# Graph network on one core: first tiles made inside the product, weight split moved and spread, bias additions removed

## The diff under test

The products are written out block by block, and beside their last blocks ScalarE and VectorE make the first tiles of the next aggregation: four (and the first steps of a fifth) for a GAT, five for a GCN. The last aggregation of layer 0 has no such product ahead of it and starts as before. The weight pieces are handled at listed steps of the aggregation (`ALONG_STEPS`, `ACROSS_STEPS`, counted over chunks) and no longer in chunk 0 alone, and their low parts are subtracted on VectorE. The additions of a bias row to the residual on GpSimd are gone. The bias of layer 0 is what its sum buffer in DRAM is filled with, in place of zeros; that of layer 2 enters h by a two-row matmul ahead of each accumulation of the product (attention weights add up to one); those of the GCN layers 1 and 3 come as two more partitions of the last count tile, which hold sqrt(degree) in high and low part, against two rows of h that hold the bias. A GCN aggregation no longer waits for low tiles outside the branch that uses them, and its matmuls are 384 columns wide where half of them had 386. The PE banks of the last product blocks are moved, so that an aggregation starts before the last two of them are read.

```diff
-TURN_AT = 8
+TURN_AT = {"gat": 5, "gcn": 6}
+MADE = {"gat": RING - 1, "gcn": RING}
+ALONG_STEPS = {"gat": (5, 7, 9, 12, 22, 32), "gcn": (4, 6, 9, 19, 29, 39)}
+ACROSS_STEPS = {"gat": (5, 7, 9, 18, 20, 27), "gcn": (4, 6, 8, 10, 12, 14)}
+LOAD_AT, LOAD_LATER = 4, 5
 SUM_BANKS, SUM_W = 4, D + 2
 MASK_PARTS = ((0, 2), (2, 5), (5, T))
...
+            return {LOAD_AT: (0, 1), **{steps[k - 2] + LOAD_LATER: (k,) for k in range(2, KD)}}
+
+        def to_make(then, t):
+
+            return t - RING if then[0] == "gcn" and RING <= t < T else None
...
-        def product_bank(r):
-
-
-            return 6 - 2 * r
+        def product_bank(r, then):
+
+
+            return 4 + 2 * r if then[1] == TW else 6 - 2 * r
...
+                if kind == "gcn":
+                    for i in range(2):
+                        sp.dma_start(h_tall[i][P:P + 2, (T - 1) * HW:(T - 1) * HW + D].bitcast(F32),
+                                     bias_dram[i, layer - 1:layer, :].broadcast_to([2, D])).then_inc(bias_in, 16)
...
-                counts(n, 0, 0, BW, 0, hook_weights(n, following))
-                with sp.Fori(1, NC2) as c:
-                    counts(n, c, 1, BW, c * BW, lambda s: residual(c) if s == 8 else None)
+                loads = loads_at(ALONG_STEPS[kind], following)
+
+                def hook(c, s):
+                    load_weights(n, loads, following, c, s)
+                    if c and s == 8:
+                        residual(c)
+                    if kind == "gcn" and s == (RING if c == 0 else T - 1):
+                        sp.wait_ge(tile_used, n["tile"] + c * T + RING)
+                        sp.dma_start(p_tall[P:P + 2, (T - 1) % RING, 0:BW].bitcast(F32), root_dram[:, c * BW:(c + 1) * BW]).then_inc(root_in, 16)
+
+                for c in range(NC2):
+                    counts(n, c, 1, BW, c * BW, lambda s: hook(c, s))
...
-                    pool.dma_start(heads_dram[t], zeros[:]).then_inc(sum_added[t % 2], 16)
+                    pool.dma_start(heads_dram[t], sum_bias[:]).then_inc(sum_added[t % 2], 16)
...
-            def piece(n, name, hd, k):
-                pool.wait_ge(w_high, 2 * n["wp"] + k + 1)
-                nc.gpsimd.tensor_tensor(w_place(1, name, k), ws[:, k % 2, :], w_place(0, name, k).bitcast(F32),
-                                        ALU.subtract).then_inc(w_low, 1)
...
-                def residual(c):
-                    for r in range(2):
-                        pool.wait_ge(bias_in, 16 * (layer + 1))
-                        pool.wait_ge(res_in[r], 16 * (n["c2"] + c + 1))
-                        nc.gpsimd.tensor_tensor(ev[:P, 2 + r, :], ev[:P, 2 + r, :], bias_row[:],
-                                                ALU.add).then_inc(res_ready, 1)
...
+            def count_high(n, c, s, width):
+                act.wait_ge(c_ld[s % RING], 16 * (2 * (n["chunks"] + c) + s // RING + 1))
+                act.wait_ge(tile_used, n["tile"] + c * T + s + 1)
+                nc.scalar.activation(p_hi[:, s % RING, 0:width], c_in[:, s % RING, 0:width], ACT.Copy).then_inc(p_high, 1)
...
+                def beside_(t):
+                    if t == 1:
+                        if beside != "scores":
+                            later_rest()
+                        input_whole(act, n)
+                    if beside == "degree" and t == 5:
+                        row(x_row, 128, n, 0, (0, 1, 2))
+                    if beside == "scores" and t == 5:
+                        act.wait_ge(maxed, 2 * n["mp"] + T + 2)
+                        row(x_row, P, n, 1, (0, 1, 2))
+                    if beside == "scores" and t == 6:
+                        act.wait_ge(t_ready, n["gat"])
+                        row(y_row, P, n, 2, (0, 1, 2))
+                    if beside == "scores" and t == 7:
+                        for s in range(MADE["gat"]):
+                            exp(n, s, then[1])
+                    if beside == "scores" and t == 8:
+                        for s in range(MADE["gat"]):
+                            high(n, s, then[1])
+                    if to_make(then, t) is not None:
+                        count_high(n, 0, t - RING, then[1])
+
+                def last():
+                    if beside == "scores":
+                        exp(n, RING - 1, then[1])
+                    else:
+                        count_high(n, 0, RING - 1, then[1])
+                    finish(T - 1, 1)
+
+                blocks_by_one(lambda t, r: split_block(n, kb, t, r), finish, started, lambda t: beside_(t) if t < T - 1 else None, last=last)
...
+            def weight_piece(n, name, hd, k, junk=r_row):
+                if vectors_of(name, hd) is not None:
+                    piece(n, name, hd, k, junk)
+                dve.wait_ge(w_high, 2 * n["wp"] + k + 1)
+                nc.vector.tensor_tensor(w_place(1, name, k), ws[:, k % 2, :], w_place(0, name, k).bitcast(F32),
+                                        ALU.subtract).then_inc(w_low, 1)
...
+            def count_low(n, c, s, width):
+                dve.wait_ge(p_high, n["tile"] + c * T + s + 1)
+                nc.vector.tensor_tensor(p_lo[:, s % RING, 0:width], c_in[:, s % RING, 0:width],
+                                        p_hi[:, s % RING, 0:width].bitcast(F32), ALU.subtract).then_inc(p_low, 1)
...
+                def beside_(t):
+                    if beside == "scores":
+                        if t < T // 2:
+                            for r in range(2):
+                                masked_max(n, t, r)
+                        if t == T // 2 - 1:
+                            columns(dict(n, mp=n["mp"] + T // 2, step=n["step"] + 2))
+                        if t == 7:
+                            dve.wait_ge(row_ready, n["rows"] + 3)
+                            for s in range(MADE["gat"]):
+                                larger(n, s, then[1])
+                        if t == 8:
+                            for s in range(MADE["gat"]):
+                                count(n, s, then[1])
+                    if to_make(then, t) is not None:
+                        count_low(n, 0, t - RING, then[1])
+
+                def last():
+                    if beside == "scores":
+                        larger(n, RING - 1, then[1])
+                        for s in range(MADE["gat"]):
+                            low(n, s, then[1])
+                    else:
+                        count_low(n, 0, RING - 1, then[1])
+                    finish(T - 1, 1)
+
+                blocks_by_one(lambda t, r: split_block(n, kb, t, r), finish, started, lambda t: beside_(t) if t < T - 1 else None, last=last)
...
-                        dve.wait_ge(res_ready, b + 1)
+                        dve.wait_ge(res_in[r], 16 * (n["c2"] + c + 1))
...
+                pieces = pieces_at(ALONG_STEPS[kind], following)
+
+                def hook(c, s):
+                    if c and s == chunk_ends(kind) + 1:
+                        statistics(c - 1, 4 * ((c - 1) % 2))
+                    if c and s == chunk_ends(kind) + 3:
+                        normalised(c - 1)
+                    if s < T and c * T + s in pieces:
+                        weight_piece(n, *following, pieces[c * T + s])
+
+                for c in range(NC2):
+                    tiles(n, c, kind, BW, c * BW, False, lambda s: hook(c, s), made=0 if c or layer == 0 else MADE[kind])
...
-                    if r == 1:
+                    if product_bank(r, then) == 4:
                         pe.wait_ge(ev_scaled, n["f1"] + 1)
+                    if then == ("gat", BW):
+                        pe.wait_ge(bias_in, 48)
                     for j in range(banks):
+                        if then == ("gat", BW):
+                            pe.matmul(ps[:P, product_bank(r, then) + j, 0:bw],
+                                      h_view(h_hi, D)[0:2, 0, D:D + 1].broadcast_to([2, P]),
+                                      bias_pair[:, j * bw:(j + 1) * bw], start=True, stop=False)
                         for k in range(kb):
                             for m, (a, b) in enumerate(PASSES):
                                 o = k * width + j * bw
-                                last = pe.matmul(ps[:P, product_bank(r) + j, 0:bw],
+                                last = pe.matmul(ps[:P, product_bank(r, then) + j, 0:bw],
                                                  (ys_hi, ys_lo)[a][:, r, k, :], w[b][:, o:o + bw],
-                                                 start=(k == 0 and m == 0), stop=(k == kb - 1 and m == 2))
+                                                 start=(k == 0 and m == 0 and then != ("gat", BW)),
+                                                 stop=(k == kb - 1 and m == 2))
                     last.then_inc(gemm_done, 1)
...
-                banks_free(n)
+                banks_free(n, True)
 
                 low = low_passes() if kind == "gcn" else None
 
-                def chunk(c, bank, hook):
+                def chunk(c, bank, hook, first=False):
 
```

(69 more changed lines are left out.)

289 lines of the change are left out of this document (143 added, 146 removed).

## The program it belongs to

```python
# GAT convolution (bias b)
h = x @ W
e = exp(leaky_relu(a_s[src] + a_d[dst]) - max over the edges of dst)
alpha = e / segment_sum(e, dst)[dst]
out = segment_sum(alpha * h[src], dst) + b
# GCN convolution (bias b)
out = segment_sum(h[src] * dinv[src] * dinv[dst], dst) + b      # dinv = 1/sqrt(degree)
```

## Baseline

| | before |
|---|---|
| median of 3 runs | 2048.82 us (2046.35 to 2053.62) |
| profiled execution: time, span | 2043.68 us, 2041.9 us |
| PE busy | 1850.8 us (91%) x9905 |
| DVE busy | 1272.6 us (62%) x2242 |
| ACT busy | 775.9 us (38%) x1487 |
| POOL busy | 374.7 us (18%) x337 |
| mean granted TensorE clock | 0.963 of full speed |

### One profiled run, no edit

The page is one execution under the profiler, slowest core; times in us unless marked ns, Lnnn a source line. Parts: engine busy times, 40 slices in busy tenths (PEclk is TensorE's granted clock), DMA queues, the critical chain, the costliest instruction groups (busy, mean ns, idle before and its releaser), DMA issues. The chain is left out here.

```text
span 2041.9 us, 32762 instructions
## 1 busy us (share of the span) xinstructions
PE 1850.8 (91%) x9905; PEld 1691.2 (83%) x9905; DVE 1272.6 (62%) x2242; ACT 775.9 (38%) x1487; POOL 374.7 (18%) x337
## 2 busy tenths in 40 slices
PE   7999989999999999997988888978999888999986
PEld 5885789978988888986888886978979888989985
DVE  6876577669577767957773464557524875243345
ACT  1434245445444544633442222233312443233221
POOL 1000033114104312403111122024200311020012
PEclk9999899999999999998999899988999999999998
DMA  3653112711541261123222033121002222021032
GB/s 93 162 151 102 61 31 69 151 39 39 113 111 34 71 146 42 51 104 103 87 71 85 27 107 101 56 62 42 27 14 79 86 82 81 0 71 40 2 100 92
DMA packets 105470, 152.47 MB, mean 75 GB/s; under 512 B 46373, under 2 KB 69065, under 8 KB 104587
## 3 DMA queue, kind: packets, MB, share of 16 engines
q1 hardware_dynamic: 96875, 119.61, 19.6%
q0 software_dynamic: 8480, 31.49, 7.1%
HBM read 113.34 MB, written 37.74 MB: 74 GB/s over the span
## 5 line engine op out<-in xcount | busy, mean ns | idle before, releaser
L2245 PE MATMUL ps<-p_hi,h_hi 125*128 125x418 f32 x840 | 286.0, 369 | 50.9 <-ACT p_hi L1193 17.8
L2245 PE MATMUL ps<-p_hi,h_lo 125*128 125x418 f32 x840 | 278.2, 360 | 0.0
L2312 PE MATMUL ps<-h_hi,p_hi 125*125 125x384 f32 (+1 forms) x800 | 204.2, 358 | 59.1 <-DVE p_lo L1733 51.9
L2245 PE MATMUL ps<-p_lo,h_hi 125*128 125x418 f32 x660 | 237.2, 359 | 0.0
L2187 PE MATMUL ps<-w_hi,ys_hi 128*125 128x384 f32 x600 | 207.6, 346 | 18.2 <-ACT ys_hi L1055 9.1
L2245 PEld LDWEIGHTS ps<-p_hi,h_hi 125*128 125x128 f32 x840 | 162.5, 194 | 69.2 <-DVE p_lo L1733 17.9
L2312 PEld LDWEIGHTS ps<-h_hi,p_hi 125*125 125x125 f32 x800 | 146.8, 195 | 76.2 <-DVE p_lo L1733 43.2
L1182 ACT ACTIVATE tb<-tb,s 125x418 f32<-125x418 f32 (+1 forms) x234 | 134.4, 583 | 197.3 <-DVE tb L1719 197.1
L2187 PE MATMUL ps<-w_lo,ys_hi 128*125 128x384 f32 x600 | 206.6, 344 | 0.0
L2187 PE MATMUL ps<-w_hi,ys_lo 128*125 128x384 f32 x600 | 205.8, 343 | 0.0
L845 POOL TENSOR_TENSOR acc<-acc,tb 125x418 f32<-125x418 f32 x135 | 165.3, 1224 | 204.6 <-DVE tb L1726 196.7
(11 more groups left out here) (199 smaller groups left out, 3495.6 us busy)
## 6 DMA issues: line engine op xcount, KB each, us to landing
c_in<-counts_dram SPq DMA_DIRECT2D x180, 102.1 KB
mask_in<-masks_dram SPq DMA_DIRECT2D x60, 305.2 KB
ws<-in_L_gnn_W_dram SPq DMA_DIRECT2D x46, 384.0 KB, 3.2
c_in<-counts_dram SPq DMA_DIRECT2D x200, 61.0 KB
heads_dram<-add POOLq DMA_DIRECT2D x30, 375.0 KB, 5.8
y_dram<-ev POOLq DMA_DIRECT2D x30, 375.0 KB, 4.5
ev<-y_dram SPq DMA_DIRECT2D x30, 375.0 KB
ev<-in_x_dram SPq DMA_DIRECT2D x20, 375.0 KB
```

Source lines behind the costliest of these rows:

```text
L2245: last = pe.matmul(ps[:, first_bank(fb, c) + f, 0:TW], h_view((h_hi, h_lo)[a], width)[:, s, f * 128:(f + 1) * 128], (p_hi, p_lo)[b][:, s % ...
L2312: last = pe.matmul(ps[:P, bank + 2 * r + j, 0:w], (p_hi, p_lo)[a][:, s % RING, r * P:(r + 1) * P], h_view((h_hi, h_lo)[b], D)[:, s, j * HA ...
```

## A guess before measuring

TensorE was taken to bound the changed stages, losing time at aggregation starts. From 2048.8 us, 48 were taken off (about 30 and 8 of idle, 10 of clock) and 3.5 added for bias matmuls: 2004 us, range 1980 to 2032.

## Measured

Change in run time: -4.4%.

The changed kernel takes 1958.07 us (1955.92 to 1961.15, 4 runs) against 2047.59 us for the kernel before on the same chip. The ratio is 0.9559 with a 95% interval of 0.9534 to 0.9584, so 89.5 us are gone. The prediction was 2004 us in a range of 1980 to 2032: the direction was right, and the gain was twice the forecast.

A forecast was written before the change was run, and what follows sets the result against it.

The forecast's parts named there:

- the 8 us of idle TensorE: In the aggregation of layer 0 and the gaps between stages: some 8 us more of idle TensorE would go.
- the 10 us that it gave to the clock: Because the gaps are shorter, about 10 us of clock deficit would come back; four stretches held 25.3 us of it.
- What bounds the kernel: In the stages changed, TensorE bounds, busy 93.34 of 106 us and 116.36 of 130; it loses time at aggregation starts.
- the first thing named: In the products, where VectorE has room, four or five tiles of the next aggregation are made; no size of its own.
- the forecast's stretches: Four stretches of the profile, holding 51.3 us of idle TensorE and 25.3 us of clock deficit.
- The 30 us: Tiles made ahead, spread weight pieces and a dropped low-tile wait would remove about 30 of 51 us of idle TensorE.
- The bias matmuls: Ahead of one aggregation, 20 two-row matmuls are added at 0.174 us each, costing 3.5 us.
- The moved split: Six VectorE operations in each of six stages, off the path while spread; no time was added for them.
- The way to a slower time: Tile making, maxima and evictions crowd VectorE inside products, each losing some 10 us: about 2065 us; slower given 0.04.

## Looking back

### Why the forecast was right in direction and half in size

The kernel went from 2047.6 to 1958.1 us, 89.5 us less where 45 were forecast. The main cause, by kernels that undo one part each, is the order of the engines' programs around the end of an aggregation. With it put back the changed kernel took 2004.5 us, 46 us more. 35 of these are the boundary between a product and its neighbours: ScalarE empties the banks of the last transposed blocks behind the first block of the next product and not ahead of it, and an aggregation starts when eight of the ten product blocks are read. The other 11 are TensorE transposing a finished chunk at step 5 or 6 of the next one and no longer at step 8. Next come GpSimd's long additions, which had stopped VectorE. The parts overlap, so their prices do not add up to the gain:

| part | price | measured how |
|---|---|---|
| order at the boundary of aggregation and product | 35 us | old order put back, less the turning step |
| turning step 5 or 6 in place of 8 | 11 us | put back alone |
| GpSimd's additions and subtractions gone | 29 us | taken away alone in the kernel before |
| weight pieces spread over chunks | 25 us (17 between the traces) | bunched in the changed kernel |
| tiles made ahead | 19 us | left out in the changed kernel |
| wait for low count tiles dropped | 4 us, inside the intervals | put back |
| graph stage longer | -15 us | trace; 10 us of it gone in the trace with the roots stored in rows |
| two-row bias matmuls | -9 us | trace |

Two steps of the forecast failed: the 8 us of idle TensorE that it gave to the layer-0 aggregation and the gaps between stages, where 37 us went, and the 10 us that it gave to the clock, where 39 came back.

- **What bounds the kernel.** The forecast said that TensorE bounds it and loses time at the start of an aggregation, where tiles, weight split and residual work want the vector engines at once. TensorE does bound it, and bunching the weight pieces again cost 25 us by the ratios, 10 us each in the two aggregations with attention vectors. But making the tiles ahead, which was the first thing named, is worth 19 us only.
- **The size of the idle time removed.** The forecast took 38 us of idle TensorE out: 30 in four of the aggregations of layers 1 to 3, and 8 in the last aggregation of layer 0 and in all gaps between stages. Measured from the graph stage to the end it fell from 171 to 100 us, so 71 us. The four aggregations gave 28 of these (69.5 to 41.5 us), and 6 more with the wait ahead of one of them (7.2 to 1.5 us), which lay in the forecast's stretches: 34 us against 30. The term of 8 us is the step that failed. The layer-0 aggregation gave 10 us, the heads 2, and the five products, with the gap up to the next aggregation and less those 6 us, 25 (35.4 to 4.6 us with them): 37 us against 8. Ahead of the five aggregations TensorE had waited 21.6 us for a first tile, and in two products 4.5 us each for an input block; in the product of layer 1 ScalarE had stood 6.74 us for TensorE's transposes of the last chunk before it rounded that block. With the old order put back, 16.4 us of waits ahead of the aggregations and 9.6 us for input blocks were there again, and the product of layer 1 took 73.5 us where the changed kernel took 64.7.
- **The 30 us came true in part by luck.** They were put down to tiles made ahead, spread pieces and a dropped wait. With no tile made ahead those four aggregations still had 41.4 us of idle TensorE behind their first matmul, as in the changed kernel (41.5). With the weight pieces bunched they had 54.8, and in the kernel before with GpSimd's long work taken away 60.1 where it had 69.5. So that idle time went by the spreading, which was named, and by GpSimd, which was not, and making ahead gained in front of the aggregations.
- **The aggregation of layer 0**, which has no tile made ahead, became 14.8 us shorter. Taking GpSimd's long work away in the kernel before made it 8.0 us shorter, and the turning step put back at 8 in the changed kernel 5.3 us longer.
- **GpSimd.** The forecast counted its work as work that competes with VectorE for the start of a stage, and no more. In the kernel before, a VectorE operation of 0.41 us took 2.76 us and ended 0.30 us after GpSimd's two bias additions. With GpSimd's long work taken away, the kernel before took 2017.7 us. With subtractions put back that nobody waits for, it took 2054.9 us, and VectorE's same operations took 1281 us, not 1226. With fills in their place, which write and do not read, it took 2015.6 us. So it is GpSimd's reading that stops VectorE, not its results being late. The Trainium skill, page SBUF — State Buffer, section Who interferes with whom, says that a VectorE instruction with two SBUF inputs contends with a GpSimd instruction that reads SBUF and not with one that only writes it. All three runs agree.
- **The clock.** The forecast gave back 10 us of clock deficit (one minus the granted clock, times the length of a stage). The sum over the stages after the graph fell from 71 to 32 us, so 39 us (the clock is read to 0.01, which leaves some us open). The aggregation of layer 1 and that of layer 2's first convolution, with 14 and 17 us of TensorE idle in them, had a mean granted clock of 0.92 (1.00 is the 2.4 GHz level, 0.5 the 1.2 GHz one); with 7 and 4 us idle they had 1.00. The direction was right and the size four times too small, and this would have been so without the gaps that were left out: the four aggregations, whose idle time was forecast well, gave back 28 us of deficit by themselves (37.9 to 9.9 us).
- **The bias matmuls.** The forecast was 3.5 us for 20 of them, at the 0.174 us from one matmul of a product to the next. Their product took TensorE 9.0 us more (80.8 us busy against 71.76). The timeline has two of them 3.70 us apart (1483.84 and 1487.54 us) with 18 product matmuls between, which at 0.174 us are 3.13 us, so such a matmul costs 0.57 us: three times the step it was priced at, and 9 to 11 us for the 20.
- **The moved split.** The forecast had six more VectorE operations in each of six stages, off the path while spread. They are 30, in five stages: VectorE has 2242 operations in the kernel before and 2272 with only the split moved to it. That spread pieces are off the path fits the bunched kernel, which was 25 us slower; that kernel bunches loads, rounding and dot products as well, so the split alone has no price.
- **The graph stage.** Nothing was forecast for it, and it lost 14.9 us. The new store of 1,250 square roots in a high and a low part, value by value, took 14.88 us on the chain of waits; it held VectorE and through it TensorE, for 8.8 us at the first head. Stored as 40-byte rows, that wait is 0.7 us and the stage 10 us shorter in the trace.
- **The way to a slower time.** Products crowded by tile making did not come: TensorE is busy for all of the 64.7 us of layer 1's product. The 2065 us given for it have no sum behind them.

The sum by measured terms, after the graph stage: 71 us of idle and 39 us of clock less 9 us of bias matmuls make 101 us, less 15 us in the graph stage 86, against 86.8 us between the two profiled spans. The last aggregation still has 26 us of idle TensorE, and had 25.

Left open: how the 35 us part between ScalarE's later emptying and the earlier start of the aggregation, beyond the waits given above; 5 us of the graph stage; and the chunk loops that are now written out and the matmuls of 384 columns in place of 386, which no run puts back. Nothing in the sum of the prices asks for a large gain from these last two.

### What to carry to other kernels

Where engines run in-order programs, look at the boundary between stages for an engine that waits for a far-off event while short work that others need stands behind it; here moving one such wait behind one block, together with an earlier start of the aggregations, was worth 35 us, and making tiles ahead 19. Then look for operations of VectorE that are several times their median length and see what GpSimd does at that time: work that nobody waits for can still be on the critical path. And price what a change adds in the stage where it is added, small stores at the start too.

### What the hardware showed that was not expected

- GpSimd work that nobody waits for cost 37 us (117.9 us of subtractions), and 105.1 us of fills, which only write, cost nothing: 2015.6 us against 2017.7 without either.
- A matmul that contracts over two rows, between matmuls over 128 rows, does not keep their pace. In the changed kernel's second product of layer 2:

```profile
1483.57 0.34 PE L2282 MATMUL ps<-w_hi,ys_lo 128*125 128x384 f32 x1
1483.84 0.43 PE L2276 MATMUL ps<-bias_pair,h_hi 2*125 2x384 f32 x1
1484.20 0.44 PE L2282 MATMUL ps<-w_hi,ys_hi 128*125 128x384 f32 x1
1484.48 0.34 PE L2282 MATMUL ps<-w_lo,ys_hi 128*125 128x384 f32 x1
```

  The starts around it are 0.27, 0.36 and 0.28 us apart, where 0.17 us is the step among equals. From 1483.57 to 1484.48 is 0.91 us; without it two steps of 0.17 us would do, so it costs 0.56 us. Why was not tried.
- Two stores of 4.9 KB in single elements took 14.88 us on the chain of waits. The Trainium skill, page DMA: Bandwidth & Descriptors, section Why small descriptors are slow (HBM only), puts such a cost down to fixed overhead of each packet and descriptor; the kernel that stores them as 40-byte rows agrees in direction, with a wait of 0.7 us for TensorE in place of 8.8.
